# A transformer block with five of its weights multiplied as plain fp32 instead of in three passes

### Which function is being tuned?

```python
c_proj = silu(c) @ W_mod + b_mod                       # 512 -> 6 * 512
shift_a, scale_a, gate_a, shift_m, scale_m, gate_m = split(c_proj, 6)
x_norm = ln(x) * (1 + scale_a) + shift_a
q, k, v = split(x_norm @ W_qkv + b_qkv, 3)             # weights "q", "sk", "sv", 512 x 512 each
attn = softmax(q @ k.T * scale) @ v                    # 16 heads
x = x + gate_a * (attn @ W_proj + b_proj)              # "proj"
q_c = ln(x) @ W_qc + b_qc                              # "qc"
k_c, v_c = split(ln(context) @ W_kvc + b_kvc, 2)       # "k", "v": context (B, 722, 512)
x = x + softmax(q_c @ k_c.T * scale) @ v_c @ W_cproj + b_cproj
h = gelu((ln(x) * (1 + scale_m) + shift_m) @ W_mlp1 + b_mlp1)
return x + gate_m * (h @ W_mlp2 + b_mlp2)
```

### What does the change do?

The five weights `q`, `sk`, `sv`, `proj` and `qc` are no longer split. Their products are one plain fp32 matmul per chunk, from the raw weight and the unsplit activation, and wait for the weight's landing. The splits of these weights (ScalarE; VectorE for `q`, `sk`, `sv`; GpSimd for `proj`, `qc`) and the rests of the activations are left out. The modulated x is now written once, by ScalarE for element 0 and by VectorE for element 1. GpSimd's memset of `k_stack` stays behind its split of `k` in place of that of `proj`. The cuts in the diff hold only the names of tiles and semaphores that go with this.

```diff
--- before.py
+++ after.py
@@ -46,7 +46,8 @@
 BIAS_COLS = _at
 
-POOL_SPLITS = ("v", "k", "proj", "qc", 2, 3, 4, 5, 7, 9, 11, 13, 15)
+WHOLE = ("q", "sk", "sv", "proj", "qc")
+POOL_SPLITS = ("v", "k", 2, 3, 4, 5, 7, 9, 11, 13, 15)
 LATE_LOW = range(6, MC)
@@ -93,17 +94,13 @@
     s += [("T", 0, t) for t in range(CT)]
     s += [("mod", 0), ("x_ln",), ("V", 0, 0), ("modturn", 0), ("V", 0, 1), ("mod", 1)]
-    split("q")
     s += [("V", 0, 2), ("modturn", 1), ("xturn", 0), ("xturn", 1), ("V", 0, 3), ("mod", 2), ("V", 0, 4), ("modturn", 2)]
-    split("sk")
     s += [("V", 0, 5)]
-    split("sv")
 
     s += [("qk", 0), ("qk", 1), ("mod", 3), ("qk", 2), ("qk", 3), ("sv", 0), ("modturn", 3), ("sv", 1)]
     split("k")
     s += [("ctx_st", 1, 0), ("scores", 0), ("qk", 4), ("ctx_st", 1, 1), ("scores", 1), ("ctx_st", 1, 2), ("qk", 5), ("ctx_st", 1, 3),
           ("qk", 6), ("ctx_st", 1, 4), ("qk", 7), ("ctx_st", 1, 5)]
-    split("proj")
     for u in range(SELF_UNITS):
@@ -115,9 +112,6 @@
         if u >= 3 and u % 2:
             s.append(("aturn", (u - 3) // 2))
-        if u in (2, 3):
-            s.append(("split", "qc", u - 2))
-
         if u < 1 + NEWTON_ROUNDS:
@@ -275,12 +269,10 @@
 
 
-def product3(pe, out, lhs_hi, lhs_lo, rhs_hi, rhs_lo, chunks):
+def product(pe, out, lhs, rhs, chunks):
 
     for c in range(chunks):
-        pe.matmul(out, lhs_hi(c), rhs_hi(c), start=(c == 0), stop=False)
-        pe.matmul(out, lhs_hi(c), rhs_lo(c), start=False, stop=False)
-        last = pe.matmul(out, lhs_lo(c), rhs_hi(c), start=False, stop=(c == chunks - 1))
+        last = pe.matmul(out, lhs(c), rhs(c), start=(c == 0), stop=(c == chunks - 1))
     return last
@@ -350,22 +342,18 @@
                  slot_layout(range(5), "raw") + cproj_raw)
     mem.update(region("v0_place", CT * D, [("v0", [P, CT, D], F32)], slot_layout((5,), "lo"), slot_layout((5,), "raw")))
-    lo_layout, raw_layout = weights("q", "sk", "sv")
-    mem.update(region("qkv_place", 3 * 4096, lo_layout, raw_layout, [("k_stack", [ROWS, NH, S], F32R)],
+    mem.update(region("qkv_place", 3 * 4096, [(f"w{n}_raw", w2k, F32) for n in ("q", "sk", "sv")], [("k_stack", [ROWS, NH, S], F32R)],
                       slot_layout(range(8, 14), "lo"), slot_layout(range(8, 14), "raw")))
-    proj_lo, proj_raw = weights("proj")
-    mem.update(region("proj_place", 4096, [("mod0_raw", w2k, F32), ("mod1_raw", w2k, F32)], proj_lo, proj_raw,
+    mem.update(region("proj_place", 4096, [("mod0_raw", w2k, F32), ("mod1_raw", w2k, F32)], [("wproj_raw", w2k, F32)],
                       [("v1", [P, CT, D], F32), ("ca_hi", [P, FC, T], F32R)],
                       [(f"h_raw{i}", [P, T], F32) for i in range(3)] + [(f"h_parts{i}", [P, 2, T], F32R) for i in range(3)]))
-    qc_lo, qc_raw = weights("qc")
-    mem.update(region("qc_place", 4096, [("mod2_raw", w2k, F32), ("mod3_raw", w2k, F32)], qc_lo, qc_raw,
+    mem.update(region("qc_place", 4096, [("mod2_raw", w2k, F32), ("mod3_raw", w2k, F32)], [("wqc_raw", w2k, F32)],
                       [("mod4_raw", w2k, F32), ("mod5_raw", w2k, F32)], slot_layout((6, 7), "lo"), slot_layout((6, 7), "raw")))
     mem.update(region("self_place", 8000,
                       [("qk", [P, 2 * FC, T], F32), ("v_self", [N, B, NH, HD + 1], F32),
                        ("prob0", [N, 4, N], F32), ("prob1", [N, 4, N], F32),
                        ("prob_t0", [N, 4, N], F32), ("prob_t1", [N, 4, N], F32),
-                       ("x_tok", [N, B, D], F32), ("x_hi", [P, FC, T], F32R), ("x_lo", [P, FC, T], F32R),
-                       ("xm", [P, FC, T], F32)],
+                       ("x_tok", [N, B, D], F32), ("xm", [P, FC, T], F32)],
                       [("c_raw0", [P, CT, D], F32)],
...
@@ -423,7 +411,9 @@
     def weights_ready(pe, name):
 
-        if name in POOL_SPLITS:
+        if name in WHOLE:
+            pe.wait_ge(landed[name], 16)
+        elif name in POOL_SPLITS:
             pe.wait_ge(sm["w_lo_pool"], NTH[("split", name, 1)])
@@ -539,8 +529,8 @@
                 return
             taken = {"T": "t_lo", "K": "k_lo_done", "V": "v_copied", "mod": "mod_copied", "modturn": "mod_added", "xturn": "xm_ready",
-                     "aturn": "att_split", "xback": "xn_lo"}[x[0]]
-            pe.wait_ge(sm[taken], NTH[x])
+                     "aturn": "att_added", "xback": "xn_ready"}[x[0]]
+            pe.wait_ge(sm[taken], B if x[0] == "xturn" else NTH[x])
 
@@ -616,16 +606,16 @@
                 fs = slice(f * P, (f + 1) * P)
                 weights_ready(pe, name)
-                pe.wait_ge(sm["x_split"], B)
+                pe.wait_ge(sm["xm_ready"], B)
                 if n >= 2:
                     pe.wait_ge(sm["qk_copied"], n - 1)
-                product3(pe, bank[:, 4 + n % 2, 0:T], lambda c: w(name, "hi")[:, c, fs], lambda c: w(name, "lo")[:, c, fs],
-                         lambda c: x_hi[:, c, :], lambda c: x_lo[:, c, :], FC).then_inc(sm["qk_mm"], 1)
+                product(pe, bank[:, 4 + n % 2, 0:T], lambda c: w(name, "raw")[:, c, fs], lambda c: xm[:, c, :], FC
+                        ).then_inc(sm["qk_mm"], 1)
             elif kind == "sv":
                 bt, = arg
                 weights_ready(pe, "sv")
-                product3(pe, bank[0:N, 2 + bt, :], lambda c: x_hi[:, c, cols(bt)], lambda c: x_lo[:, c, cols(bt)],
-                         lambda c: w("sv", "hi")[:, c, :], lambda c: w("sv", "lo")[:, c, :], FC).then_inc(sm["sv_mm"], 1)
+                product(pe, bank[0:N, 2 + bt, :], lambda c: xm[:, c, cols(bt)], lambda c: w("sv", "raw")[:, c, :], FC
+                        ).then_inc(sm["sv_mm"], 1)
             elif kind == "scores":
@@ -676,13 +666,11 @@
                 c, = arg
                 weights_ready(pe, "proj")
-                pe.wait_ge(sm["att_split"], c + 1)
+                pe.wait_ge(sm["att_added"], c + 1)
                 pe.wait_ge(sm["sub_done"], SELF_UNITS)
                 for f in range(FC):
                     fs = slice(f * P, (f + 1) * P)
-                    pe.matmul(bank[:, f, 0:T], w("proj", "hi")[:, c, fs], a_hi[:, c, :], start=(c == 0), stop=False)
-                    pe.matmul(bank[:, f, 0:T], w("proj", "hi")[:, c, fs], a_lo[:, c, :], start=False, stop=False)
-                    mm = pe.matmul(bank[:, f, 0:T], w("proj", "lo")[:, c, fs], a_hi[:, c, :], start=False, stop=(c == FC - 1))
+                    mm = pe.matmul(bank[:, f, 0:T], w("proj", "raw")[:, c, fs], a[:, c, :], start=(c == 0), stop=(c == FC - 1))
                     if c == FC - 1:
@@ -707,9 +695,8 @@
                     freed(LAST_OF["norm", f])
                 weights_ready(pe, "qc")
-                pe.wait_ge(sm["xn_lo"], B)
-                product3(pe, bank[:, f, 0:T], lambda c: w("qc", "hi")[:, c, fs], lambda c: w("qc", "lo")[:, c, fs],
-                         lambda c: a_hi[:, c, :], lambda c: a_lo[:, c, :], FC).then_inc(sm["qc_mm"], 1)
+                pe.wait_ge(sm["xn_ready"], B)
+                product(pe, bank[:, f, 0:T], lambda c: w("qc", "raw")[:, c, fs], lambda c: a[:, c, :], FC).then_inc(sm["qc_mm"], 1)
             elif kind == "M":
@@ -855,11 +842,7 @@
                 name, half = arg
                 act.wait_ge(landed[name], 16)
-                if name == "proj":
-                    act.wait_ge(sm["mod_mm"], 2)
-                elif name == "qc":
-                    act.wait_ge(sm["mod_mm"], 4)
-                elif name in (6, 7):
+                if name in (6, 7):
                     act.wait_ge(sm["mod_mm"], 6)
@@ -894,12 +877,14 @@
             elif kind == "xturn":
                 bt, = arg
+                if bt == 1:
+                    continue
                 act.wait_ge(sm["x_turned"], bt + 1)
                 act.wait_ge(sm["mod_added"], 2)
                 for f in range(FC):
-                    last = act.activation(x_hi[:, f, cols(bt)], bank[:, at, f * N:(f + 1) * N], ACT.Identity,
+                    last = act.activation(xm[:, f, cols(bt)], bank[:, at, f * N:(f + 1) * N], ACT.Identity,
                                           bias=mod[:, f, bt:bt + 1], scale=mod[:, FC + f, bt:bt + 1])
-                last.then_inc(sm["x_high"], 1)
+                last.then_inc(sm["xm_ready"], 1)
             elif kind == "qk":
@@ -925,13 +910,13 @@
                     act.wait_ge(sm["qk_mm"], 2 * FC)
                     act.wait_ge(sm["sv_mm"], B)
-                act.activation(a_hi[:, f, :], bank[:, at, 0:T], ACT.Identity, bias=b("v", f)).then_inc(sm["att_added"], 1)
+                act.activation(a[:, f, :], bank[:, at, 0:T], ACT.Identity, bias=b("v", f)).then_inc(sm["att_added"], 1)
             elif kind == "xback":
                 bt, = arg
                 act.wait_ge(sm["xn_back"], bt + 1)
                 act.wait_ge(sm["proj_mm"], FC)
-                act.activation(a_hi[:, :, cols(bt)], bank[:, at, 0:FC * N].rearrange("p (f t) -> p f t", f=FC), ACT.Copy
-                               ).then_inc(sm["xn_hi"], 1)
```

(32 more changed lines are left out.)

### Where does the old version spend its time?

The page is one execution under the profiler, slowest core; times in us unless marked ns, Lnnn a source line. Parts: engine busy times, 40 slices in busy tenths (PEclk is TensorE's granted clock), DMA queues, the critical chain, the costliest instruction groups (busy, mean ns, idle before and its releaser), DMA issues.

```text
span 321.9 us, 5380 instructions; the slowest of 8 cores (314.7 to 321.9 us)
## 1 busy us (share of the span) xinstructions
PE 271.6 (84%) x2090; PEld 236.9 (74%) x2090; DVE 179.2 (56%) x373; ACT 121.1 (38%) x257; POOL 98.5 (31%) x102
## 2 busy tenths in 40 slices
PE   0089999996397999999599999999999962799993
PEld 0077778885296998899498677777789851799993
DVE  3575453669787357533445645344452368577745
ACT  1061756260343133322115432233364251487731
POOL 0050020559341000000004744345374374236600
PEclk9999999999579599999879955555555596599999
DMA  7999974000356885139527977571330168300001
GB/s 185 287 364 340 330 239 172 6 1 0 81 132 156 186 193 141 37 105 209 127 92 229 257 148 149 168 179 48 131 133 0 14 249 264 130 0 2 1 2 51
DMA packets 15823, 44.57 MB, mean 138 GB/s; under 512 B 1966, under 2 KB 5166, under 8 KB 14006
## 3 DMA queue, kind: packets, MB, share of 16 engines
q1 hardware_dynamic: 15798, 44.23, 47.8%
HBM read 37.05 MB, written 7.14 MB: 137 GB/s over the span
## 4 chain that ended last, share of the span: by engine, by line
PE 67%; DVE 15%; DMA 9%; ACT 3%; issue 3%; SPq 2%; DVEq 0%; ACTq 0%
PE bank L751 11%; PE bank L770 5%; DMA mod_raw<-in_w_chunks_dram 5%; PE bank L726 5%; PE bank L290 4%; DVE top L1115 4%; PE bank L841 3%; PE bank L571 3%; DMA scratch_k_parts<-k_lo 3%; PE bank L572 3%; PE bank L573 3%; PE bank L281 2%; PE bank L585 2%; PE bank L586 2%; PE bank L587 2%
## 5 line engine op out<-in xcount | busy, mean ns | idle before, releaser
L1296 POOL TENSOR_TENSOR sums<-probs 128x300 f32<-128x300 f32 x32 | 26.6, 832 | 113.3 <-ACT probs L955 112.1
L1168 DVE TENSOR_REDUCE neg_top<-bank 100x1 f32<-100x724 f32 x32 | 28.9, 910 | 29.6 <-PE bank L726 29.5
L955 ACT ACTIVATE probs<-bank 128x300 f32<-128x300 f32 x64 | 26.0, 420 | 49.5 <-PE bank L751 46.2
L751 PEld LDWEIGHTS bank<-q_stack,k_stack 98*128 98x128 f32 x192 | 36.2, 276 | 6.8 <-issue 5.1
L751 PE MATMUL bank<-q_stack,k_stack 98*128 98x100 f32 x192 | 39.3, 362 | 0.7 <-DMA q_stack<-nt_lo 0.7
L1271 POOL TENSOR_TENSOR mlp_lo<-mlp_raw,mlp_hi 128x512 fp32r<-128x512 f32 x18 | 23.3, 1323 | 18.0 <-ACT mlp_hi L866 18.0
L726 PE MATMUL bank<-k_stack,q_stack 96*100 96x362 f32 x64 | 23.4, 457 | 3.7 <-DVE neg_top L1168 3.7
L585 PE MATMUL bank<-c_hi,wk_hi 128*128 128x362 f32 (+1 forms) x64 | 24.9, 389 | 1.8 <-DVE k_lo L1082 1.8
L1082 DVE SCALAR_TENSOR_TENSOR k_lo<-bank,bias,k_hi 128x362 fp32r<-128x362 f32 (+1 forms) x16 | 9.5, 593 | 29.6 <-ACT k_hi L893 29.6
L586 PE MATMUL bank<-c_lo,wk_hi 128*128 128x362 f32 (+1 forms) x64 | 23.9, 373 | 0.0
L587 PE MATMUL bank<-c_hi,wk_lo 128*128 128x362 f32 (+1 forms) x64 | 23.6, 369 | 0.0
(11 more groups left out here) (177 smaller groups left out, 664.8 us busy)
## 6 DMA issues: line engine op xcount, KB each, us to landing
k_stack<-scratch_k_parts SPq DMA_DIRECT2D x24, 361.0 KB, 5.8
mlp_raw<-in_w_mlp_dram SPq DMA_DIRECT2D x16, 512.0 KB, 6.4
mod_raw<-in_w_chunks_dram SPq DMA_DIRECT2D x6, 1024.0 KB, 17.9
scratch_k_parts<-k_hi SPq DMA_DIRECT2D x8, 361.0 KB, 6.4
scratch_k_parts<-k_lo SPq DMA_DIRECT2D x8, 361.0 KB, 6.7
c_raw<-in_ctx_dram SPq DMA_DIRECT2D x10, 256.0 KB, 4.8
q_stack<-scratch_q_parts SPq DMA_DIRECT2D x6, 200.0 KB, 5.4
wv_raw<-in_w_chunks_dram SPq DMA_DIRECT2D x1, 1024.0 KB, 12.8
```

The lines of the kernel that those rows point to most:

```text
L751: mm = pe.matmul(bank[0:n, TS_BANK + t // 3, (t % 3) * N:(t % 3 + 1) * N], k_stack[:, head, at_t:at_t + n], q_stack[:, head, cols(bt)], st ...
L1168: dve.tensor_reduce(neg_top[:, h:h + 1], bank[0:N, M_BANKS[h % 2]:M_BANKS[h % 2] + 2, 0:HALF], AX.XY, ALU.max, negate=True).then_inc(sm["n ...
```

### How long did it take before?

| | us |
|---|---|
| median of 3 runs, slowest core | 321.96 (321.1 to 322.85) |
| profiled execution, its slowest core (core 5) | 321.9 |
| the eight cores of that execution | 314.7 to 321.9 |

### Faster or slower?

The kernel now needs 3.7% less time.

The kernel takes 315.48 us, median of 5 runs (311.65 to 322.74), beside 322.85 us for the kernel before in 5 runs (321.1 to 328.29). Both medians hold runs in which one half of the cores ran at a lower clock than the other half, and the ratio leaves these out: 0.9632, 95% interval 0.9542 to 0.9723, about 12 us faster.

A forecast was written before the change was run, and what follows sets the result against it. TensorE's own work bounds from the first value product to the self scores' inputs, then VectorE's queue in self attention. Terms of -14 + 3 = -11 us, taken as -10, gave 312 us, 303 to 320, with 86% for faster by over 0.5%.

The forecast's parts named there:

- -6 us for the memset: Self attention: k_stack's memset starts some 6 us earlier, so VectorE's standstill of 9.6 us shrinks to about 4: -6 us.
- -4.5 for the splits: Two VectorE standstills of 2.3 us behind the splits of the cross query's weight vanish: -4.5 us.
- TensorE's own work: Plain products in place of three-pass ones: 0 to +4 us over 64 chunks, 1 to 2 us more for self values; taken as +3 us.
- The two self value products: Self value products on TensorE, with 512 columns, made plain: they add 1 to 2 us.
- the other 64 chunks: Plain products of 200 columns on TensorE: 0.33 to 0.40 us a chunk against 0.33, 0 to +4 us in all.
- a smaller plain product: 32 plain instructions of 128 columns on four column tiles take about 1.05 us; from this, 0.17 to 0.20 us at 200 columns.
- The clock: Stretch behind the standstills: TensorE should not fall to 0.59, where 11.4 us would take 6.7; half counted, -2.5 us.
- Shorter handoffs: Shorter ways from turned activations to products give about 1 us.
- The allowance for work that would meet TensorE's own: Self attention: some of the -11 us sum will meet TensorE's own work, so the forecast says -10.
- The slower kernel that was feared: Earlier memset blocks VectorE for 9.7 us, key products covered the splits' standstills, plain products cost 6 us: 327 us; slower 8%.

### Why was the prediction right, and which of its steps missed?

**The main cause.** In the kernel before, GpSimd worked on SBUF during self attention: a memset of 9.8 us and two splits of 2.4 us, besides the end of the split of the projection's weight. A small VectorE operation on SBUF that met one of them ran until it ended, with all of VectorE's queue behind it, and TensorE waited, 8.3 us in one piece behind the memset. The change lets the memset start earlier and drops the two splits, and TensorE's wait is 2.9 us. With the memset only let forward on the kernel before, the stretch of self attention and projection fell from 54.8 to 48.2 us (-6.6; from the first key product to the last transposition of context 1, median of the eight cores of one execution, as in all that follows). With only the splits of `qc` put back into the changed kernel, unused, it rose from 42.7 to 48.2 us (+5.5, from 43.0 to 49.9 over the cores). The two add up to the 12.1 us that the change took from this stretch. With the splits of both weights put back, unused, the whole kernel was at 1.004 (0.995 to 1.012) of the time before, though in the stretch itself only 7.5 to 9.3 of the 12.1 us came back. So the plain products by themselves show no gain in the whole time; most of the gain, if not all, came from work that plain weights make needless. Where a split was moved or put back, ScalarE's rounding of that weight went with it. That VectorE's standstill itself costs the time is shown by the run that changed only the order of VectorE's steps: with the small ones behind the memset, the stretch fell from 42.7 to 37.9 us.

**Who meets whom.** The Trainium skill, "SBUF — State Buffer", section "Who interferes with whom", says that VectorE and GpSimd share one pair of ports, locked for a whole instruction, which VectorE needs for a `tensor_scalar` in a two-port mode, or for two inputs in SBUF against a GpSimd instruction that reads SBUF. The traces agree case by case: beside the memset, which only writes, a `tensor_scalar` on six elements took 4.89 us, while a reduction, a subtraction and a three-operand step that take their large input from PSUM took 0.56 to 0.59 us. Beside a split, which reads, a `tensor_tensor` with both inputs in SBUF took 2.3 us.

**The standstills: -6 us for the memset and -4.5 for the splits were forecast, and the second was too large.** The mechanism held: the long standstill of VectorE went from 9.7 us to 4.9 (not "about 4"), the two of 2.3 us are gone. For TensorE the first is worth 5.4 us, a wait of 8.3 us that became one of 2.9. The step that failed is to count the splits' standstills for TensorE at their full length. Its key products covered half of them: in the kernel before it waited some 2 to 3 us more on five cores and not at all on three, and with the splits of `qc` put back into the changed kernel its idle time rose by 2.2 us. In all, TensorE's idle time in the stretch fell by 7.5 us (10.6 to 3.1), where 10.5 were forecast. The -6.6 and +5.5 us of the two experiments hold the clock's share besides.

**TensorE's own work: +3 us was forecast, and this term was too large.** The stretch with the self products grew by about 1.1 us, from 42.3 to 43.4. The two self value products, forecast at 1 to 2 us, cost 1.4 (eight chunks of 512 columns, 0.86 us each in place of 0.68); it is the other 64 chunks, forecast at 0 to 4 us, that cost next to nothing. A chunk of 200 columns takes 0.34 to 0.36 us as plain fp32 and 0.33 in three passes, the low end of the 0.33 to 0.40 that was estimated from a smaller plain product. The projection, at 0.34 us for a chunk, adds almost nothing. The Trainium skill, "FP8 and Floating Point Precision", section "TensorE Precision Notes", counts four passes for true fp32. By that, and with one column in each cycle of 2.4 GHz (the three-pass products of 512 columns follow each other every 0.23 us, where 512 cycles are 0.21), four passes of 200 columns are an estimated 0.33 us; the trace agrees, with 0.34 to 0.36 us. It does so at 512 columns too: four passes give an estimated 0.85 us, and the trace has 3.43 us for four chunks, 0.86 for one.

**The clock: -2.5 us was forecast, since TensorE should no longer fall to 0.59. It still fell, and the clock gave more all the same.** The remaining standstill left TensorE idle for 2.9 us, and all eight cores fell to 0.50 behind it. Six came back after 6.8 us (a stretch of 42.7 us); two stayed at 0.50 for 23.9 us, with key products that follow each other every 0.30 us in place of 0.17 (49.9 us). The step that failed is the belief that less idle time is enough: a standstill half as long still drops the clock. Only when the standstill was gone altogether, with VectorE's small steps moved behind the memset, did the clock stay at 1.00, on seven of eight cores, and the stretch was 37.9 us with hardly any spread. But the low clock is shorter than before, when the eight cores spent 13.7 to 30.7 us at 0.50 in this stretch. The time in which TensorE worked fell from 44.3 us to 39.6, for nearly the same work, so about 4.7 us go with the clock, in place of 2.5.

So the total came out close in part by luck: the idle time was forecast 3 us too large and the clock's gain 2 us too small, the plain products were forecast 2 us too dear, and 1 us for shorter handoffs did not come.

**Shorter handoffs: -1 us was forecast and is not seen.** With only `q`, `sk` and `sv` plain, without their splits, the stretch with the self products took 43.0 us in place of 42.3, and self attention 55.0 in place of 54.8. For the attended values and the cross query, no wait of TensorE for their rests is in either trace of the slowest core, and the stretch with the cross query took 26.7 us before and 26.8 after.

**The allowance for work that would meet TensorE's own was not needed**: of the -11 us that the terms gave, 1 us was taken back for it, but the stretch with self attention gave 12.1 us, and the later stretches kept their length or fell. The slower kernel that was feared rested on the memset blocking VectorE for its full length at the head of self attention. That did not happen, since the first VectorE operation that needs what the memset holds comes 4.9 us after the memset's start.

**What the total hides.** The sum of all medians is -12 us, but two of its terms do not belong to the change: the start was 1.8 us later, cross attention 2.9 us shorter (98.0 in place of 100.9), both with the same instructions. Cross attention took from 82.7 to 103.7 us over the cores of all the executions, with the clock. On the two profiled slowest cores this even turns the picture: their self attention differs by 4.9 us only (54.8 and 49.9), since the core profiled after is one of those with the long low clock, and cross attention by 5.3 (103.7 and 98.4). One core's span would have named the wrong stage; the medians of eight do not.

### What carries over to other kernels?

When a weight's split is dropped, look first at the engine that made the split and at which operations of other engines stand still while it works: here 0.17 us operations of VectorE, on six elements, cost up to 9.7 us each because they met a GpSimd instruction. Before GpSimd's work is removed, try to move VectorE's small SBUF operations away from it: on top of the change that took another 4.8 us from self attention, and the kernel with both stood at 306.2 us beside 324.2 for the kernel before (two and three runs). Alone, on the kernel before, it was not tried. Plain fp32 in place of three passes of fp32r costs TensorE about nothing at 200 columns (0.34 to 0.36 us against 0.33) and a quarter more at 512 (0.86 against 0.68), so it is a fair trade where the split is in another engine's way, as here.

### What did the runs show of the hardware that was not expected?

- An idle time of 2.9 us on TensorE was followed by a fall to a granted clock of 0.50 on all eight cores, and what came then differed from core to core at the same work: 0.50 lasted 6.8 us on core 7 and 23.9 us on core 1, with TensorE busy all the time. This made the stretch 42.6 to 42.7 us on six cores and 49.9 on two, with nothing in between.
- A memset of two partitions took 9.74 us for 11,552 elements in each, 0.84 ns per element, and held up VectorE's `tensor_scalar` on all 128 partitions for all that was left of it (9.67 us in the kernel before, 4.89 after).
